# Bitwise threshold search without predicated copies, a reordered scan, and one block for the chunk recurrence

## What was changed

Search: the kept threshold and the candidate become one tile. Its next bit is set while TensorE counts, and one exclusive or takes the last bit away again where the count was too small; the bits lie ready in a table, and VectorE's loop is unrolled.

```diff
-                    v.memset(thr[:], 0)
-                    v.memset(bit[:], 1 << 29)
+                    for i in range(30):
+                        v.memset(bits[:, i:i + 1], 1 << 29 - i)
+                    v.memset(bits[:, 30:31], 0)
+                    v.memset(cand[:], 1 << 29)
                     v.wait_ge(S["spread"], 7 * 16)
-                    with v.Fori(0, 30) as i:
-                        v.drain()
-                        v.tensor_tensor(cand[:], thr[:], bit[:], ALU.bitwise_or)
+                    for i in range(30):
                         v.drain()
                         v.tensor_scalar(eqm[:], SQ[:], cand[:].bitcast(F32), 0.0, ALU.is_ge, ALU.add, accum_out=cnt[:]
                                         ).then_inc(S["count_ready"], 1)
-                        v.tensor_scalar(bit[:], bit[:], 1, None, ALU.logical_shift_right)
+                        v.tensor_tensor(cand[:], cand[:], bits[:, i + 1:i + 2], ALU.bitwise_or)
                         v.wait_ge(S["folded"], i + 1)
-                        v.tensor_scalar(mask[:], ps_c[:, 0:1], CAP - 0.5, None, ALU.is_ge)
+                        v.tensor_scalar(clear[:], ps_c[:, 0:1], CAP - 0.5, float(1 << 29 - i), ALU.is_lt, ALU.mult)
                         v.drain()
-                        v.copy_predicated(thr[:], mask[:], cand[:])
+                        v.tensor_tensor(cand[:], cand[:], clear[:], ALU.bitwise_xor)
```

```diff
+                def product(i):
                     v.wait_ge(S["k_read"], i + 1)
-                    v.tensor_tensor(kv[:, i % 2], gk_e[:, i % 2], ps_v[i % 2][:], ALU.mult).then_inc(S["kv_done"], 1)
...
+                    v.tensor_tensor(kv[:, i % 2], gk_e[:, i % 3], ps_v[i % 2][:], ALU.mult).then_inc(S["kv_done"], 1)
...
-                    v.drain()
-                    v.tensor_tensor(state[:, n], state[:, n], ps_q[i % 2][:], ALU.mult).then_inc(S["state_ready"], 1)
-                for b in range(NB):
-                    for n in range(NT):
-                        product(b * NT + n)
-                        v.drain()
-                        run(b, n)
+                product(0)
+                for i in range(ALL):
+                    b, n = i // NT, i % NT
+                    scan(i)
+                    if i + 1 < ALL:
+                        product(i + 1)
+                    weigh(i)
...
+                        spread_dq(b * NT + n)
+                        if b * NT + n == 0:
+                            spread_k(1)
+                        spread_v(b * NT + n + 1)
+                        spread_k(b * NT + n + 2)
                         if n == 1 and b:
                             add_up(b - 1, 1)
                         if n == 5:
                             add_up(b, 0)
```

```diff
-            solve_and_convolve3(nc, g, VT, G, taps, MS, D, mats, invs, load_ring)
-            chunk_scan3(nc, g, OT, spill, invs, VT, taps, D, MS, MK2, G, eye, ring, ring_loaded)
+        recurrence3(nc, g, w, VT, G, taps, MS, MK2, OT, spill, mats, invs)
...
+            AHEAD, PER = 78, 3
+            conv_of = [conv[AHEAD + PER * i:AHEAD + PER * (i + 1)] for i in range(NHB)]
+            LEAD = 24
+            late_of = [late[LEAD + 6 * i:LEAD + 6 * (i + 1)] for i in range(NHB)]
...
+                    for t in range(NG):
+                        sp.wait_ge(S["solved"], t + 1)
+                        sp.dma_start(invs.rearrange("(t b) h n e c -> t (b h n) (e c)", b=2)[t],
+                                     MT[:, t].rearrange("p e c -> p (e c)")).then_inc(stored[t], 16)
+                        if t:
+                            load_inverses(t - 1)
...
+                    convolve(conv[:AHEAD])
                     solve(0)
                     for i in range(NHB):
                         if i + 1 < NHB:
                             solve(i + 1)
-                        taps_of(i)
+                        convolve(conv_of[i])
                         step_matrices(i)
```

More of the change, by code:

```diff
@@ L1266, in route1 @@
             base = k3.sb("f1_base", [128, 1])
-            thr, cand, bit, mask = (k3.sb(f"f1_{n}", [128, 1], I32) for n in ("thr", "cand", "bit", "mask"))
+            cand, clear = (k3.sb(f"f1_{n}", [128, 1], I32) for n in ("cand", "clear"))
+            bits = k3.sb("f1_bits", [128, 31], I32)
             cnt, need, off = (k3.sb(f"f1_{n}", [128, 1]) for n in ("cnt", "need", "off"))
@@ L1884, in scan2 @@
     NT = len(ORDER)
+    ALL = NB * NT
     ctx = ExitStack()
@@ L1888, in scan2 @@
         selI, selJ, pick = mix["selI"], mix["selJ"], mix["pick"]
-        gk_e, kv = (k.sb(f"a2_{n}", [128, 2, T]) for n in ("gk_e", "kv"))
+        gk_e, kv = k.sb("a2_gk_e", [128, 3, T]), k.sb("a2_kv", [128, 2, T])
         state = k.sb("a2_state", [128, NT, T])
@@ L1895, in scan2 @@
         ps_y = k.ps("a2_ps_y", [128, T])
-        S = {n: g.sem(f"a2_{n}") for n in ("gated", "expanded", "k_read", "kv_done", "scanned", "state_ready", "picked",
+        S = {n: g.sem(f"a2_{n}") for n in ("gated", "k_spread", "v_spread", "expanded", "k_read", "kv_done", "scanned", "state_ready", "picked",
                                            "y_read")}
@@ L1901, in _, with spread, spread_k, spread_v @@
             def _(pe):
[L1902 to L1905, removed]
+                def spread(ps, name, sel, i, turn):
+                    b, t = i // NT, ORDER[i % NT]
+                    rows = slice(32 * ((t // 2 + turn) % 4), 32 * ((t // 2 + turn) % 4) + 32)
+                    return pe.matmul(ps[:], sel[rows, t % 2], mix[name][rows, b], start=True, stop=True)
+                def spread_k(i):
+                    if i >= ALL:
+                        return
+                    if i % NT == 0 and i // NT >= GATED_EARLY:
+                        pe.wait_ge(S["gated"], i // NT - GATED_EARLY + 1)
                     if i:
                         pe.wait_ge(S["k_read"], i)
+                    spread(ps_k, "gk", selI, i, 3).then_inc(S["k_spread"], 1)
+                def spread_v(i):
+                    if i >= ALL:
+                        return
                     if i >= 2:
                         pe.wait_ge(S["kv_done"], i - 1)
+                    spread(ps_v[i % 2], "v", selJ, i, 1).then_inc(S["v_spread"], 1)
+                def spread_dq(i):
+                    if i >= 2:
                         pe.wait_ge(S["scanned"], i - 1)
                         pe.wait_ge(S["state_ready"], i - 1)
[L1912 to L1916, removed]
+                    spread(ps_q[i % 2], "q", selI, i, 0)
+                    spread(ps_d[i % 2], "keep", selI, i, 3).then_inc(S["expanded"], 1)
                 def add_up(b, half):
@@ L1939, in copy @@
                 def copy(i):
[L1940 to L1943, removed]
+                    a.wait_ge(S["k_spread"], i + 1)
+                    if i >= 3:
+                        a.wait_ge(S["kv_done"], i - 2)
+                    a.copy(gk_e[:, i % 3], ps_k[:]).then_inc(S["k_read"], 1)
                 def sum_out(b):
@@ L1963, in product, with scan, weigh @@
                     v.wait_ge(S["k_read"], i + 1)
-                    v.tensor_tensor(kv[:, i % 2], gk_e[:, i % 2], ps_v[i % 2][:], ALU.mult).then_inc(S["kv_done"], 1)
-                def run(b, n):
-                    i = b * NT + n
-                    if b:
+                    v.wait_ge(S["v_spread"], i + 1)
+                    if i >= 2:
+                        v.wait_ge(S["scanned"], i - 1)
+                    v.tensor_tensor(kv[:, i % 2], gk_e[:, i % 3], ps_v[i % 2][:], ALU.mult).then_inc(S["kv_done"], 1)
+                def scan(i):
+                    v.wait_ge(S["expanded"], i + 1)
+                    v.wait_ge(S["kv_done"], i + 1)
+                    if i >= NT:
                         v.wait_ge(S["picked"], i // 4 - 1)
-                    v.tensor_tensor_scan(state[:, n], ps_d[i % 2][:], kv[:, i % 2], 0.0, ALU.mult, ALU.add
+                    v.tensor_tensor_scan(state[:, i % NT], ps_d[i % 2][:], kv[:, i % 2], 0.0, ALU.mult, ALU.add
                                          ).then_inc(S["scanned"], 1)
-                    v.drain()
-                    v.tensor_tensor(state[:, n], state[:, n], ps_q[i % 2][:], ALU.mult).then_inc(S["state_ready"], 1)
-                for b in range(NB):
-                    for n in range(NT):
-                        product(b * NT + n)
-                        v.drain()
-                        run(b, n)
-                        if n == 3 and GATED_EARLY <= b + 1 < NB:
-                            gated(b + 1)
+                def weigh(i):
+                    v.wait_ge(S["scanned"], i + 1)
+                    v.tensor_tensor(state[:, i % NT], state[:, i % NT], ps_q[i % 2][:], ALU.mult
+                                    ).then_inc(S["state_ready"], 1)
+                product(0)
[5 more added lines that the diff above has]
+                    weigh(i)
+                    if n == 3 and GATED_EARLY <= b + 1 < NB:
+                        gated(b + 1)
             @block.gpsimd
@@ L2515 @@
 MIXED3 = 15
```

(170 more changed lines are left out.)

27 lines of the change are left out of this document (6 added, 21 removed).

## What the kernel has to compute

```python
# layer 1, routing: each of 32 experts keeps its `cap` best-scoring tokens
score = jnp.where(routed, probs, -jnp.inf)
idx = jnp.argsort(-score, axis=0)[:cap].T
# layer 2, attention: 16 heads, an 8x8 state each, one step per token
state = state * dt[..., None, None] + gt[..., None, None] * (kt[..., :, None] * vt[..., None, :])
yt = jnp.einsum('bhd,bhde->bhe', qt, state)
# layer 3, attention: delta rule in chunks of 32 tokens, and a convolution on v
attn = -jnp.einsum('bhncd,bhned->bhnce', kbc, kc) * strict_lower
for i in range(1, chunk):
    upd = jnp.einsum('...j,...ji->...i', attn[..., i, :], attn[..., :, :i])
    attn = attn.at[..., i, :i].add(upd)
attn = attn + jnp.eye(chunk, dtype=q.dtype)
u = attn @ vc
w = attn @ kbc
outs = [dwconv_causal(x, w) for w in (ms_w3, ms_w15, ms_w31)]
```

## The kernel as it stood

| what | value |
|---|---|
| median of 3 runs | 2757.29 us (2756.32 to 2766.99) |
| the profiled execution, its own time | 2774.52 us |
| span of the profile | 2772.7 us |
| PE (TensorE) busy | 2078.4 us, 75% |
| DVE (VectorE) busy | 1833.9 us, 66% |
| ACT (ScalarE) busy | 1172.5 us, 42% |
| POOL (GpSimd) busy | 426.8 us, 15% |
| mean granted TensorE clock | 0.847 of full speed |

### Profiler output for the unedited kernel

How to read it: one execution, slowest core, us unless ns; L and a number is a source line. 1 busy time by engine, 2 the same in 40 slices (tenths; PEclk the granted TensorE clock), 3 DMA queues, 4 the chain that set the end, 5 groups by cost and what they waited for, 6 DMA issues and landing times. The chain is left out here.

```text
span 2772.7 us, 44122 instructions
## 1 busy us (share of the span) xinstructions
PE 2078.4 (75%) x15996; PEld 1054.4 (38%) x15996; DVE 1833.9 (66%) x2939; ACT 1172.5 (42%) x2401; POOL 426.8 (15%) x575
## 2 busy tenths in 40 slices
PE   4476777751347868888886976699869887888898
PEld 3011112431227812222224411298644444555544
DVE  6688887756783487877822489633356677767665
ACT  3699996320001226656652422233443302127433
POOL 3000000000282122221211044011450000000100
PEclk9689889875578959989975867699989988998899
DMA  7422110000264612322210000122121333200000
GB/s 284 106 42 40 29 23 0 15 0 10 76 200 130 166 29 45 52 39 36 37 12 8 1 30 31 35 88 83 42 57 59 93 111 96 76 7 1 22 1 31
DMA packets 146878, 155.35 MB, mean 56 GB/s; under 512 B 53148, under 2 KB 122458, under 8 KB 146706
## 3 DMA queue, kind: packets, MB, share of 16 engines
q1 hardware_dynamic: 130904, 117.69, 16.5%
q0 software_dynamic: 12928, 25.47, 3.8%
q10 hardware_dynamic: 2880, 9.96, 1.0%
HBM read 87.38 MB, written 68.55 MB: 56 GB/s over the span
## 5 line engine op out<-in xcount | busy, mean ns | idle before, releaser
L787 DVE TENSOR_REDUCE a_nmax<-a_first 128x2 f32<-128x1024 f32 x256 | 307.8, 1220 | 95.1 <-PE a_first L884 92.9
L865 ACT ACTIVATE a_E<-a_scores 128x512 f32<-128x512 f32 x512 | 278.3, 597 | 185.0 <-PE a_scores L898 181.7
L381 ACT ACTIVATE a_E<-a_scores,a_nmax 128x512 f32<-128x512 f32 x512 | 343.3, 724 | 19.9 <-DVE a_nmax L340 19.5
L340 DVE TENSOR_REDUCE a_nmax<-a_scores 128x2 f32<-128x1024 f32 x256 | 300.4, 1218 | 34.7 <-PE a_scores L398 33.2
L398 PE MATMUL a_scores<-a_Vh,a_Kh 48*128 48x512 bf16 x512 | 113.4, 460 | 134.2 <-ACT a_E L381 102.6
L898 PE MATMUL a_scores<-a_Qh,a_Kh 51*128 51x512 bf16 x512 | 150.2, 424 | 49.5 <-ACT a_E L865 39.5
L409 PE MATMUL a_out<-a_E,a_QS 128*32 128x512 f32 x1024 | 163.2, 716 | 2.4 <-DVE a_QS L350 2.2
L911 PE MATMUL a_out<-a_E,a_V 128*32 128x512 f32 x1024 | 155.0, 681 | 0.2 <-POOL a_V L721 0.2
L884 PE MATMUL a_first<-a_Kh,a_Qh 48*128 48x512 bf16 x512 | 126.0, 430 | 30.8 <-DVE a_nmax L787 23.9
L1915 PE MATMUL a_ps_q<-a_yT,a_selI 32*128 32x512 f32 x128 | 101.4, 883 | 58.6 <-DVE a_state L1973 42.8
L398 PEld LDWEIGHTS a_scores<-a_Vh,a_Kh 48*128 48x128 bf16 x512 | 24.8, 96 | 303.6 <-ACT a_E L381 224.4
(11 more groups left out here) (468 smaller groups left out, 4649.0 us busy)
## 6 DMA issues: line engine op xcount, KB each, us to landing
f_up<-in_L_up SPq DMA_DIRECT2D x32, 256.0 KB, 3.3
slots<-zeros ACTq DMA_DIRECT2D x12, 640.0 KB, 15.0
a_rows_k<-a_parts SPq DMA_DIRECT2D x16, 384.0 KB, 3.4
a_Kh<-a_rows_k SPq DMA_DIRECT2D x16, 384.0 KB, 5.9
a_Vh<-a_rows_v SPq DMA_DIRECT2D x16, 384.0 KB, 9.8
a_Qh<-a_rows_q SPq DMA_DIRECT2D x32, 192.0 KB, 4.7
a_Kh<-a_rows_k SPq DMA_DIRECT2D x32, 192.0 KB, 5.0
f_xe<-slots SPq DMA_DIRECT2D x40, 128.0 KB, 2.0
```

The source lines that it names most:

```text
L340: v.tensor_reduce(nmax[:, rd % 2, r1, :, q], ps_s[u % 3][:], AX.X, ALU.max, negate=True).then_inc(S["max_ready"], 1)
L381: m = a.activation(E[:, u % NE, x], ps_s[u % 3][:, x], ACT.Exp, bias=nmax[:, rd % 2, r1, x, q:q + 1], accum_out=Z[:, rd % 2, r1, x, q:q + 1])
L787: v.tensor_reduce(out, ps_f[u % 2][:], AX.X, ALU.max, negate=True).then_inc(S["max_ready"], 1)
L865: a.activation(E[:, u % NE, x], ps_s[x][:], ACT.Exp, scale=SCALE).then_inc(S["exp_ready"], 1)
```

## Timing with the edit

Run time went down by 2.1%.

The changed kernel takes 2701.38 us (median of 10 runs) against 2757.01 us: the ratio of the runs is 0.9791, 95% interval 0.9764 to 0.9819, so it is about 58 us (50 to 65) faster.

A forecast was written before the change was run, and what follows sets the result against it. The prediction took the three changed stages to lie one after another on the path, so savings of 13 us (search), 19 us (layer 2's scan) and 11 us (layer 3) sum to 43 us: 2714 us expected, range 2695 to 2733.

The forecast's parts named there:

- The three stages lie one after another: Search, layer 2's scan and layer 3 follow each other on the path; savings of 13, 19 and 11 us sum to 43 us.
- The search, forecast 13 us: Threshold search: copy to next count falls from 0.68 to about 0.25 us, 0.43 us in each of 30 rounds.
- The scan, forecast 19 us: Layer 2's scan: new order with inputs made earlier cuts drains and waits for the k copy, 187 to about 168 us.
- down to VectorE's busy time and a few waits, about 168 us: Layer 2's scan: VectorE busy 165.4 of 187 us; the stage was taken down to that plus few waits, 19 us less.
- Early spreading: Layer 2's scan: each VectorE operation gets an input made at least one operation earlier; TensorE, busy 126.6 us, still fits beside it.
- Layer 3, forecast 20 us earlier and 10 us given back: Layer 3: loads behind their own stores start half batches some 20 us earlier; TensorE's added products return 10 us; net 11 us.
- 12 more convolution products: Layer 3's half batches: TensorE takes over 12 more products, each two matmuls of 0.43 us, costing 10 us.
- The way to slower: Layer 2's scan: four spreading products stop overlapping, a group about 2 to 3.5 us, scan 224 us, kernel 2770 us; slower 0.03.

## Afterwards

### Why the prediction was right, and where its sum was short

The forecast was 2714 us, 43 us less; the kernel takes 2701 us, about 58 us (50 to 65) less. The main cause is the scan of layer 2: changed alone, it made the kernel 26 us faster (ratio 0.9907, 0.9873 to 0.9940). The gain is that of two drains, the program's own orders to wait until the operation ahead has ended, which the new order of VectorE's three operations does without: with them put back, and everything else of the new scan kept, the kernel took 2752.86 us, ratio 1.0017 to the one before.

- **The three stages lie one after another, so their savings add up.** Right. With the search changed alone the kernel was 16 us faster (10 to 21), with the scan alone 26 us (16 to 35), with layer 3 alone 7 us (2 to 13); together 49 us, and 58 us (50 to 65) were measured with all three. The 9 us between them lie within the intervals.
- **The search, forecast 13 us.** Right in mechanism and size: in the traces of the whole change and of the search alone the stage went from 87.4 to 75.1 us, a round from 2.89 to 2.45 us. The exclusive or stands where the predicated copy stood, and the old or with its loop is gone from the path.
- **The scan, forecast 19 us.** This is the term that was too small; the stage gave 26.5 us, and 22 us in the trace of the scan changed alone. The step that was mis-sized is "down to VectorE's busy time and a few waits, about 168 us". Busy time of 165.4 us was taken for a floor, but it isn't one: without a drain an operation starts about 0.08 us before the record of the one ahead ends, so with the same operations the busy time fell by 14 us, to 151 us. The idle time, on the other hand, fell by less than the 19 us of the forecast, by 12 us, from 21.6 to 9.2 us: its two errors went opposite ways. A round without a wait went from 2.69 to 2.31 us, 24 us in 64 rounds. The forecast also counted on fewer waits for the copy of k; they fell from 8.4 to 0.4 us, but the scans then waited 6.3 us for the decay. What the stage spends beyond rounds without a wait was 12 us before and 10 us after, so the waits paid for little.
- **Early spreading.** The forecast said that every VectorE operation would get an input made at least one operation earlier. For k and v that takes the early spreading, which is the condition of the gain and not its source: with the new order on VectorE but all four operands of a group spread together, the products waited 92.9 us for the copy of k, the stage took 249.6 us and the kernel 2819.54 us.
- **Layer 3, forecast 20 us earlier and 10 us given back.** Right: the first product with an inverse comes 21.8 us earlier after the first tap product. The half batches took 117 us in the mean of three traces of the merged form (the two blocks as one), 107 us in the mean of five of the old one, so 10 us come back, and 12 us stay where 11 us were forecast. That the kernel is 12 us faster by it isn't shown so closely: changed alone it gave 7 us (2 to 13). The profile before had the longest of those five (110.7 us), and the pair of profiles shows 16.6 us. The reason given for the old gap, that the block ends there, was right but incomplete: the block ended when 32 tap sums on VectorE were done, at 2317.54 us, and the loads were issued at 2317.86 us. In a run in which all stores had to land before the first load, but in the one block, 17 of the 22 us stayed gained, 11.3 by the earlier issue of the loads and 5.4 by faster loads. That eight loads of q, issued beside the first loads of inverses, made those slow (9.1 us from issue to the first product, 3.6 to 4.2 us in the merged forms) is likely, but wasn't tried alone. So the 10 us are right in size, but not shown in cause. The forecast put them down to 12 more convolution products; VectorE's additional work there, which it called a little, is 17.7 us against the fastest of the five, mostly tap sums that used to run before the first product; and the granted clock differs as well (at the merged form's 0.94 the old form took 108.7 us). None of these was tried alone.
- **The way to slower**, that the four spreading products would no longer overlap on TensorE, came true in part, and cost little. In the trace after, they start 0.02 to about 1 us apart, where before all four of a group started within 0.02 us. With the drains put back into the new scan TensorE was busy 153.5 us at a granted clock of 0.70, in the kernel before 126.1 us at 0.72, so a group took 2.4 instead of 2.0 us, not the 3.5 us of the forecast. VectorE's round hid that: after, TensorE was busy 129.4 of 160.1 us, at a clock of 0.85.

On the drains, the Trainium skill, "VectorE: DVE Perf Modes", section "The DRAIN you can't avoid", says that a pipeline flush follows every VectorE operation and that leaving out semaphores between operations doesn't save it. A drain that the program itself asks for comes on top of that here: two of them cost 0.48 us of a 2.79 us round. The Trainium skill, "VectorE: DVE Perf Modes", section "Two Vector instructions with no wait between them", has a held instruction start only when every earlier one has finished; what holds it is, in the main, an input or output that begins in another group of 32 partitions than the last one did in the same memory. Here all three operations begin at partition 0 in every tile, so that rule doesn't hold them, and the trace agrees: without a drain they start 0.07 to 0.08 us ahead of the last record's end.

### What to carry to other kernels

Where one engine is busy almost all the time, look at the starts of consecutive operations rather than at its busy share: a gap between dependent operations that returns in every round is a price that another order can hide, provided that the operands arrive one operation earlier. Put independent work between a producer and its consumer on the same engine, and move the suppliers ahead with it. The new order with its suppliers but with the drains kept gained nothing here, and the new order without its suppliers lost 70 us. It wasn't tried whether a semaphore wait in place of each drain, in the old order, would have won a part of it. At the end of a block, ask which engine ends last and whether the next transfer needs that work at all.

### What the runs showed of the hardware that was not expected

The granted TensorE clock of the scan stage was not the same for the same products in another order: 0.85 after, 0.81 with the scan alone changed, 0.71 to 0.73 in four kernels with the old scan, 0.70 with the drains put back and 0.60 without the early spreading, where TensorE waited 103.2 us for weighings (25.4 us after). Within the stage after, two successive matmuls of a group start 0.53 us apart (1647.68 to 1648.21 us) where the granted clock of the stretch was 1.00, the level of 2.4 GHz, and 0.98 us apart (1639.53 to 1640.51 us) where it was 0.50, that of 1.2 GHz. The two windows:

```profile
1639.50:1644.50 5.00, 4.75 (x19) 1.92 (x22) 5.00 (x7) 0.61 (x2) 3.41 (x4) 0.50 0.15 52
...
1647.60:1653.00 5.40, 4.87 (x27) 2.06 (x23) 5.13 (x7) 2.65 (x4) 2.59 (x3) 1.00 0.12 41
```

So the stage with the shortest rounds had the faster products too, though VectorE's rounds set its time. What in the order brings the clock up, no run shows.

The same code between search and scan took 880.6 us at a granted clock of 0.83 and 854.8 us at 0.87, with 856 to 864 us at 0.85 to 0.87 in six other kernels. A difference of two profiled spans (80.6 us here) can therefore be some 40% larger than the change is worth (58 us); stages have to be compared one by one.
